# New places for the last three batches of a feed-forward chain that runs inside an attention, in an eight-core Trainium2 kernel

## The chip, the cores and the metric

The kernel runs on the eight cores of one Trainium2 chip. Each core has eight of the 64 batches and all weights, and no core waits for another. The metric is the device time of the slowest core, in microseconds (us); a median of several executions is compared.

## The reference, cut to what matters

Four layers, each a cross-attention and a feed-forward block, both added to x. The change touches the end of layer 3 only. Its feed-forward block works on a layer-normalised x of 128 tokens by 128 features per batch:

```
def fp4_quant_dequant(x):                      # blocks of 16 along the last dim
    scale = max(max(abs(xb)) / 6, 1e-12)
    return GRID[searchsorted(MID, abs(xb / scale))] * sign(xb) * scale

def fp4_linear(x, w): return einsum('bsk,nk->bsn', quant(x), quant(w))

x = x + L3_xattn(ctx, mask, layernorm(x))      # 16 heads, 77 + 128 keys
x = x + fp4_linear(silu(fp4_linear(layernorm(x), w_gate)) * fp4_linear(layernorm(x), w_up), w_down)   # 128 -> 352 -> 128
```

## The kernel before

Every engine executes one list of instructions in program order, and semaphores join the engines. The program is built from eight phases (attention and feed-forward of four layers). Phase 6 is the attention of layer 3: eight batches of four steps (G = 4), each step one group of four heads, numbered i = 0 to 31, and three steps 32 to 34 that drain the pipeline. In step 32 come the sums of the last head group (reciprocal L539, normalisation of the probabilities L542) and the addition of batch 6's attention output (L507); in step 34 comes the addition of batch 7's (L507).

Phase 7, `quantised`, is a guest of phase 6. Its work per batch is a chain in which every operation waits for the one before by a semaphore `chain`:

- STATS, MOMENTS on VectorE (L1735, L1737), VARIANCE, ROOT on GpSimd (L1754, L1756), NORMED on VectorE (L1739)
- QX to QX+9, ten small steps that quantise the normalised x (L1506 to L1526), on VectorE, with QX+6 to QX+9 on GpSimd for all batches but the last
- XT (transpose, TensorE L1771), XT_OUT (copy, ScalarE L1792), GATE (product, L1773), TANH (ScalarE L1794), SILU (VectorE L1741), UP (product, L1778), H (VectorE L1743). For batches 6 and 7 UP comes straight behind GATE and TANH behind UP
- QH to QH+9, the ten steps that quantise the hidden values (352 wide), on VectorE
- HT (three transposes, L1781), HT_OUT (two copies, L1797, L1798), Y (product, L1784), ADDED (addition to x, L1745)

Three sets of buffers serve the chains: batch 7 has its own, the others use two in turn. Where each operation of batch b stands in the program is given by tables of pairs (step, gap): the operation is issued in step 4 b + 8 + step, in that numbered gap of the host's step. VectorE has six gaps in a step, TensorE four, ScalarE three, GpSimd two. Steps from 35 on have no host. So "(-1, 0)" of batch 7 is step 35, gap 0, "(1, 3)" of batch 6 is step 33, gap 3, and "(4, 5)" of batch 5 is step 32, gap 5. In a gap VectorE issues the lower batch first, TensorE the higher one.

Whatever waits at the head of an engine's list holds all that is behind it. The order in the code is the order of work.

Text names an operation with its batch: SILU5 is SILU of batch 5, QX7+4 the fifth quantising step of batch 7's x. add6 and add7 are the two attention additions of L507, out7 the product of L234 ahead of add7.

Of the kernel before, what the change touches and what calls it, by code (L numbers as in the profile page):

```python
# [74 lines left out]
class Turns:  # L75
# [14 lines left out]
    def before(self, b, i):  # L90
        return self.count[(b, i)]
# [3 lines left out]
def attention(k, z, phase, me, prev, sb, sem):  # L95
    nc = k.nc
    layer = {0: 0, 2: 1, 6: 3}[phase]
    C, S, NB = z.c, z.s, z.nb
    G = {0: 2, 1: 2, 3: 4}[layer]
# [21 lines left out]
    XT = TURNS.index(("xt", 0))  # L121
# [463 lines left out]
    def vector_step(dve, i):  # L585
        b, g = divmod(i, G)
        if i == G * NB + 2:
            add_out(dve, NB - 1, before(NB + 1, 0))
            for gap in range(6 if guest else 0):
                guest.vector(dve, i, gap)  # L590
            return
        in_slot(b, g, 0, evacuate_dve)
        behind = 0 < i <= G * NB
        if behind and (layer == 3 or b == NB):
            for part in range(3):
                sums(dve, b, g, i, part)
# [36 lines left out]
        if guest:
            guest.vector(dve, i, 3)
        dve.wait_ge(peak_done, FREED * (i + 1))
        if FUSED:
            nc.vector.tensor_scalar(minus_peak[:, :], peak[:, :], -SCALE, None, ALU.mult).then_inc(shifted, 1)  # L637
        else:
            nc.vector.tensor_tensor(heads_of(p, NK), heads_of(raw, NK),
                                    peak[:, :].rearrange("p (r s) -> p r s", r=2).unsqueeze(3).to_broadcast([S, 2, SL, NK]),  # L640
                                    ALU.subtract).then_inc(shifted, 1)
        if layer == 0:

            if behind:
                sums(dve, b, g, i, 0)
                sums(dve, b, g, i, 1)
            in_slot(b, g, 2, evacuate_dve)
        in_slot(b, g, 3, evacuate_dve)
        if guest:
            guest.vector(dve, i, 4)  # L650
        if b + 2 < NB:
            if g < LN:
                norm_parts[g](dve, b + 2)
            if g == G - 1:
                norm_end(dve, b + 2)
        if guest:
            guest.vector(dve, i, 5)
# [983 lines left out]
def quantised(k, z, phase, me, prev, sb, sem):  # L1641
    nc = k.nc
    NB, F = z.nb, z.f
# [16 lines left out]


    vector_at, tensor_at, scalar_at, pool_at = ([dict(x) for _ in range(NB)] for x in (VECTOR_AT, TENSOR_AT, SCALAR_AT, POOL_AT))
    vector_at[NB - 3] |= {SILU: (4, 5), H: (5, 0), QH: (5, 1), QH + 1: (5, 1), QH + 2: (5, 2), QH + 3: (5, 2), QH + 4: (5, 3), QH + 5: (5, 3),
                          QH + 6: (5, 4), QH + 7: (5, 4), QH + 8: (5, 5), QH + 9: (5, 5), ADDED: (7, 0)}
    tensor_at[NB - 3] |= {GATE: (4, 2), UP: (5, 0), HT: (6, 0), Y: (6, 3)}
    scalar_at[NB - 3] |= {HT_OUT: (6, 1)}
    vector_at[NB - 2] |= {STATS: (0, 2), MOMENTS: (0, 3), NORMED: (1, 0), QX: (1, 1), QX + 1: (1, 2), QX + 2: (1, 2), QX + 3: (1, 3), QX + 4: (1, 4),
                          QX + 5: (1, 5), SILU: (3, 1), H: (3, 2), QH: (3, 3), QH + 1: (3, 4), QH + 2: (3, 4), QH + 3: (3, 5), QH + 4: (3, 5),
                          QH + 5: (4, 0), QH + 6: (4, 0), QH + 7: (4, 1), QH + 8: (4, 2), QH + 9: (4, 3), ADDED: (5, 3)}
    tensor_at[NB - 2] |= {XT: (2, 2), GATE: (2, 3), UP: (2, 3), HT: (5, 0), Y: (5, 1)}  # L1670
    scalar_at[NB - 2] |= {XT_OUT: (2, 2), TANH: (3, 0), HT_OUT: (5, 0)}
    pool_at[NB - 2] |= {QX + 6: (1, 1), QX + 7: (1, 1), QX + 8: (1, 1), QX + 9: (1, 1)}
    vector_at[NB - 1] |= {STATS: (-2, 0), MOMENTS: (-2, 0), NORMED: (-2, 3), QX: (-2, 3), QX + 1: (-2, 4), QX + 2: (-2, 4), QX + 3: (-2, 5), QX + 4: (-2, 5),
                          QX + 5: (-1, 0), QX + 6: (-1, 1), QX + 7: (-1, 2), QX + 8: (-1, 3), QX + 9: (-1, 4), SILU: (0, 4), H: (0, 4), QH: (0, 5),
                          QH + 1: (0, 5), QH + 2: (1, 0), QH + 3: (1, 0), QH + 4: (1, 1), QH + 5: (1, 2), QH + 6: (1, 3), QH + 7: (1, 4), QH + 8: (1, 5),
                          QH + 9: (1, 5), ADDED: (2, 2)}
    tensor_at[NB - 1] |= {XT: (0, 0), GATE: (0, 1), UP: (0, 1), HT: (2, 0), Y: (2, 1)}
    scalar_at[NB - 1] |= {XT_OUT: (0, 0), TANH: (0, 1), HT_OUT: (2, 0)}
    pool_at[NB - 1] = {VARIANCE: (-2, 1), ROOT: (-2, 1)}

    three = lambda name, shape: [sb(f"{name}{i}", shape) for i in range(3)]
# [10 lines left out]
    def start(b):  # L1692
        return 4 * b + 8
# [411 lines left out]
```

## Time and profile before

| | us |
|---|---|
| median of 3 runs | 797.75 |
| other two runs | 797.39, 884.3 |
| time of the profiled execution | 796.74 |
| span of its slowest core (core 4) | 795.2 |
| spans of cores 0 to 7 | 785.1, 785.9, 786.9, 791.0, 795.2, 792.9, 791.2, 789.6 |
| TensorE busy in core 4 | 714.1 (90%) |
| VectorE busy in core 4 | 483.0 (61%) |

The profile follows the slowest core of one execution; times in it are counted from the span's start, and the profiled time is 1.54 us above the span. 884.3 is an execution in the chip's disturbed state and isn't used. The page cuts the span into 40 slices: TensorE is busy in nine tenths or more of most, and in seven, five and four tenths of the last three. The change lies in those, from 751 us on.

### The profile page before, as it was taken

Reading aid. Unit: us, or ns where it says so; the run is one execution under the profiler, and the core shown is the slowest. Engines: PE = TensorE matmul, PEld = TensorE weight load, DVE = VectorE, ACT = ScalarE, POOL = GpSimd, SP = SyncE. Lnnn points to the kernel's source line nnn. Section 1 sums busy time; section 2 is a strip of 40 time slices with the busy share of each in tenths; the row PEclk is TensorE's granted clock in tenths of the full one; section 3 lists DMA queues with packets and bytes.
Section 4 is the critical chain, followed back from the end, with each engine's and each line's share of the span. In section 5 each row is a group of like instructions: output and inputs, shape, how many; then the busy total and the mean of one; then the engine's idle time right before and its main releaser. Section 6 shows DMA issues by size and latency. Waiting matters only on the chain.

```text
span 795.2 us, 18390 instructions; the slowest of 8 cores (785.1 to 795.2 us)
## 1 busy us (share of the span) xinstructions
PE 714.1 (90%) x5769; PEld 601.6 (76%) x5769; DVE 483.0 (61%) x1381; ACT 384.8 (48%) x982; POOL 132.9 (17%) x218
## 2 busy tenths in 40 slices
PE   4998999999999799999999996997999999999754
PEld 2776999877887799998888784775877767776632
DVE  2898467698888576764343434762445656765544
ACT  2676333265665422224334332544777767766510
POOL 3210242200000122111000004641002111201110
PEclk9999799999999999999999998999999999999885
DMA  6940000000000020000000000000000000000000
GB/s 162 317 175 2 2 1 2 2 1 1 2 1 2 2 107 2 3 1 2 1 2 1 2 1 2 1 1 2 1 2 2 1 2 8 2 1 8 1 8 7
DMA packets 4373, 16.72 MB, mean 21 GB/s; under 512 B 684, under 2 KB 3309, under 8 KB 3514
## 3 DMA queue, kind: packets, MB, share of 16 engines
q1 hardware_dynamic: 4138, 15.48, 6.1%
q8 instruction: 51, 0.84, 0.4%
q14 instruction: 40, 0.33, 0.1%
q10 hardware_dynamic: 144, 0.08, 0.0%
HBM read 15.03 MB, written 0.52 MB: 20 GB/s over the span
## 4 chain that ended last, share of the span: by engine, by line
PE 68%; issue 11%; DVE 11%; ACT 5%; POOL 3%; DVEq 1%; DMA 0%; ACTq 0%; POOLq 0%
PE banks L1096 8%; PE banks L294 5%; PE banks L1108 4%; PE banks L773 4%; PE banks L234 4%; PE banks L816 3%; PE banks L216 3%; PE banks L223 3%; PE banks L272 2%; PE banks L220 2%; PE banks L317 2%; PE banks L1307 2%; PE banks L793 2%; PE banks L757 2%; PE banks L252 2%
## 5 line engine op out<-in xcount | busy, mean ns | idle before, releaser
L1096 PE MATMUL banks<-part_xn_t,w 128*128 128x128 f32 x768 | 103.7, 279 | 0.3 <-DVE part_h L1195 0.3
L1096 PEld LDWEIGHTS banks<-part_xn_t,w 128*128 128x128 f32 x768 | 95.3, 195 | 1.2 <-issue 1.2
L64 POOL TENSOR_SCALAR rstd<-moments 128x1 f32<-128x1 f32 x64 | 12.2, 190 | 467.1 <-DVE moments L58 466.8
L1108 PE MATMUL banks<-w,part_h 128*128 128x128 f32 x512 | 74.7, 279 | 0.1
L294 PE MATMUL banks<-constants,part_probs 128*77 128x128 f32 (+1 forms) x512 | 74.6, 282 | 0.2 <-issue 0.2
L294 PEld LDWEIGHTS banks<-constants,part_probs 128*77 128x77 f32 (+1 forms) x512 | 62.1, 151 | 9.8 <-issue 8.0
L1108 PEld LDWEIGHTS banks<-w,part_h 128*128 128x128 f32 x512 | 64.8, 192 | 1.0 <-issue 0.2
L628 DVE TENSOR_REDUCE part_peak<-banks 128x4 f32<-128x820 f32 (+1 forms) x48 | 44.8, 933 | 30.5 <-PE banks L272 26.1
L987 POOL TENSOR_TENSOR r_ex<-constants,r_shifted 128x8 f32<-128x8 f32 (+1 forms) x24 | 50.0, 2082 | 77.7 <-DVE r_shifted L983 77.7
L1208 DVE SCALAR_TENSOR_TENSOR x_all<-banks,part_gates,x_all 128x128 f32<-128x128 f32 x128 | 44.4, 347 | 21.7 <-PE banks L1108 16.5
L463 ACT ACTIVATE part_probs<-banks,part_minus_peak 128x205 f32<-128x205 f32 x128 | 53.3, 433 | 3.4 <-DVE part_minus_peak L637 3.4
L1159 ACT ACTIVATE part_silu<-banks 128x256 f32<-128x256 f32 x64 | 24.5, 382 | 52.4 <-PE banks L1096 46.1
L434 ACT ACTIVATE part_probs_t<-banks 77x512 f32<-77x512 f32 x64 | 37.9, 592 | 21.7 <-PE banks L294 21.5
L542 DVE TENSOR_TENSOR part_probs<-part_probs,part_recip 128x820 f32<-128x820 f32 (+1 forms) x48 | 45.1, 939 | 3.4
L440 ACT ACTIVATE part_probs_t<-banks 77x512 f32<-77x512 f32 (+1 forms) x64 | 37.9, 593 | 8.7 <-PE banks L294 8.7
L66 POOL TENSOR_TENSOR rstd<-rstd,constants 128x1 f32<-128x1 f32 x64 | 37.2, 581 | 10.1 <-POOL rstd L64 0.9
L816 PEld LDWEIGHTS banks<-v,part_probs_t 78*128 78x128 f32 x256 | 32.2, 192 | 7.4 <-issue 7.4
L272 PE MATMUL banks<-part_k_t,part_q_t 64*128 64x205 f32 x256 | 32.5, 373 | 0.0
L816 PE MATMUL banks<-v,part_probs_t 78*128 78x65 f32 x256 | 32.2, 269 | 0.0
L539 DVE RECIPROCAL part_recip<-part_total 128x8 f32<-128x8 f32 (+1 forms) x64 | 12.0, 187 | 33.2 <-ACT part_probs L463 31.1
L321 PE MATMUL banks<-part_probs_t,part_v 77*64 77x128 f32 x256 | 28.8, 293 | 3.5 <-ACT part_probs_t L440 3.4
L450 ACT ACTIVATE w<-banks 128x256 f32<-128x256 f32 x32 | 12.3, 383 | 38.6 <-PE banks L322 38.6
(238 smaller groups left out, 1576.5 us busy)
## 6 DMA issues: line engine op xcount, KB each, us to landing
w<-in_w SPq DMA_DIRECT2D x1, 3076.0 KB, 25.8
w<-in_w SPq DMA_DIRECT2D x1, 2064.0 KB, 15.9
w<-in_w SPq DMA_DIRECT2D x1, 2060.0 KB, 15.3
w<-in_w SPq DMA_DIRECT2D x1, 2049.5 KB, 30.2
w<-in_w SPq DMA_DIRECT2D x1, 2049.0 KB, 9.0
w<-in_w SPq DMA_DIRECT2D x1, 1160.0 KB, 32.4
x_all<-in_x SPq DMA_DIRECT2D x4, 128.0 KB, 11.3
out_x<-x_all SPq DMA_DIRECT2D x4, 128.0 KB, 1.7
```

Of the source, the lines that this page charges most:

```text
L272: last = nc.tensor.matmul(score[:, r, c * NK:(c + 1) * NK], q_t[par][rows, ch * S:(ch + 1) * S], k_t[par][rows, ch * NK:(ch + 1) * NK], st ...
L294: last = nc.tensor.transpose(pt[part][0:height, j * 128:(j + 1) * 128], p[:, r, keys], k.ident)
L434: nc.scalar.activation(probs_t[0:C, 0, :], pt[0][0:C, :], ACT.Copy).then_inc(t0_free, 1)
L440: nc.scalar.activation(probs_t[0:height, 1, :], pt[1][0:height, :], ACT.Copy).then_inc(t1_free, 1)
L463: last = nc.scalar.activation(p[:, r, c * NK:(c + 1) * NK], score[:, r, c * NK:(c + 1) * NK], ACT.Exp, bias=minus_peak[:, h:h + 1], scale= ...
L542: nc.vector.tensor_tensor(p, p, recip[0][:, :].rearrange("p (r s) -> p r s", r=2).unsqueeze(3).to_broadcast([S, 2, SL, NK]), ALU.mult).the ...
L628: nc.vector.tensor_reduce(peak[:, :].rearrange("p (r s) -> p r s", r=2), heads_of(raw, NK), AX, ALU.max).then_inc(peak_done, 1)
L816: last = nc.tensor.matmul(pv[:, r, c * VD:(c + 1) * VD], probs_t[gg][:, r, c * S:(c + 1) * S], v[vp][:, gg * HG + 2 * c + r, :], start=Tru ...
L987: self.nc.gpsimd.tensor_tensor(self.ex, self.k.euler[:, 0:1].to_broadcast([128, self.e]), self.shifted, ALU.pow).then_inc(self.r.ex_ready, 1)
L1096: last = nc.tensor.matmul(up[n % UPS][:, j * 128:(j + 1) * 128], w_in[:, col:col + 128], xn_t[b % 2][:, :], start=True, stop=True)
L1108: last = nc.tensor.matmul(down[m % 2][:, i * 128:(i + 1) * 128], h[m % 4][:, (2 * i + c) * 128:(2 * i + c + 1) * 128], w_out[:, (u * PER + ...
L1208: nc.vector.scalar_tensor_tensor(out=row, in0=down[m % 2][:, i * 128:(i + 1) * 128], scalar=gates[bb % 2][:, e:e + 1], in1=row, op0=ALU.mu ...
```

## The change

In the three drain steps and behind them, operations of batches 5, 6 and 7 get other places:

- Step 32, VectorE: the last reciprocal and normalisation (L539, L542) are issued ahead of add6 instead of behind it.
- Batch 6: NORMED and QX to QX+3 move from step 33 to step 32 (gap 4), ahead of SILU5; QX+4 and QX+5 to step 33, gap 0, ahead of H5. GpSimd's QX+6 to QX+9 stand behind ROOT6 in step 32. XT moves ahead of out7, GATE and UP ahead of Y5. SILU and H move from step 35 to 34, its QH steps from 35 and 36 to 34 and 35.
- Batch 7: NORMED from step 34, gap 3 to gap 2. QX+1 to QX+9 are spread over steps 34 and 35, between the steps of batch 6's hidden values. From XT to ADDED everything is a step earlier in number.
- Batch 5: UP is behind the second probability transposes of step 33 instead of ahead of them, its QH steps are shifted by up to one gap, and ADDED goes from step 35 to step 34, gap 5.
- The program ends a step earlier.

No instruction is added or removed.

```diff
-        in_slot(b, g, 0, evacuate_dve)
+        last_sums_first = layer == 3 and i == G * NB
+        if not last_sums_first:
+            in_slot(b, g, 0, evacuate_dve)
         behind = 0 < i <= G * NB
...
+        if last_sums_first:
+            in_slot(b, g, 0, evacuate_dve)
         in_slot(b, g, 1, evacuate_dve)
...
-    vector_at[NB - 3] |= {SILU: (4, 5), H: (5, 0), QH: (5, 1), QH + 1: (5, 1), QH + 2: (5, 2), QH + 3: (5, 2), QH + 4: (5, 3), QH + 5: (5, 3),
-                          QH + 6: (5, 4), QH + 7: (5, 4), QH + 8: (5, 5), QH + 9: (5, 5), ADDED: (7, 0)}
-    tensor_at[NB - 3] |= {GATE: (4, 2), UP: (5, 0), HT: (6, 0), Y: (6, 3)}
+    vector_at[NB - 3] |= {SILU: (4, 5), H: (5, 1), QH: (5, 1), QH + 1: (5, 2), QH + 2: (5, 2), QH + 3: (5, 3), QH + 4: (5, 3), QH + 5: (5, 4),
+                          QH + 6: (5, 4), QH + 7: (5, 4), QH + 8: (5, 5), QH + 9: (5, 5), ADDED: (6, 5)}
+    tensor_at[NB - 3] |= {GATE: (4, 2), UP: (5, 2), HT: (6, 0), Y: (6, 2)}
...
-    vector_at[NB - 2] |= {STATS: (0, 2), MOMENTS: (0, 3), NORMED: (1, 0), QX: (1, 1), QX + 1: (1, 2), QX + 2: (1, 2), QX + 3: (1, 3), QX + 4: (1, 4),
-                          QX + 5: (1, 5), SILU: (3, 1), H: (3, 2), QH: (3, 3), QH + 1: (3, 4), QH + 2: (3, 4), QH + 3: (3, 5), QH + 4: (3, 5),
-                          QH + 5: (4, 0), QH + 6: (4, 0), QH + 7: (4, 1), QH + 8: (4, 2), QH + 9: (4, 3), ADDED: (5, 3)}
-    tensor_at[NB - 2] |= {XT: (2, 2), GATE: (2, 3), UP: (2, 3), HT: (5, 0), Y: (5, 1)}
-    scalar_at[NB - 2] |= {XT_OUT: (2, 2), TANH: (3, 0), HT_OUT: (5, 0)}
-    pool_at[NB - 2] |= {QX + 6: (1, 1), QX + 7: (1, 1), QX + 8: (1, 1), QX + 9: (1, 1)}
+    vector_at[NB - 2] |= {STATS: (0, 2), MOMENTS: (0, 3), NORMED: (0, 4), QX: (0, 4), QX + 1: (0, 4), QX + 2: (0, 4), QX + 3: (0, 4), QX + 4: (1, 0),
+                          QX + 5: (1, 0), SILU: (2, 3), H: (2, 4), QH: (2, 5), QH + 1: (3, 0), QH + 2: (3, 0), QH + 3: (3, 1), QH + 4: (3, 2),
+                          QH + 5: (3, 3), QH + 6: (3, 3), QH + 7: (3, 4), QH + 8: (3, 5), QH + 9: (3, 5), ADDED: (4, 4)}
+    tensor_at[NB - 2] |= {XT: (1, 3), GATE: (2, 1), UP: (2, 1), HT: (3, 3), Y: (4, 0)}
+    scalar_at[NB - 2] |= {XT_OUT: (1, 2), TANH: (2, 2), HT_OUT: (3, 2)}
+    pool_at[NB - 2] |= {QX + 6: (0, 1), QX + 7: (0, 1), QX + 8: (0, 1), QX + 9: (0, 1)}
...
-    vector_at[NB - 1] |= {STATS: (-2, 0), MOMENTS: (-2, 0), NORMED: (-2, 3), QX: (-2, 3), QX + 1: (-2, 4), QX + 2: (-2, 4), QX + 3: (-2, 5), QX + 4: (-2, 5),
-                          QX + 5: (-1, 0), QX + 6: (-1, 1), QX + 7: (-1, 2), QX + 8: (-1, 3), QX + 9: (-1, 4), SILU: (0, 4), H: (0, 4), QH: (0, 5),
...
-    tensor_at[NB - 1] |= {XT: (0, 0), GATE: (0, 1), UP: (0, 1), HT: (2, 0), Y: (2, 1)}
-    scalar_at[NB - 1] |= {XT_OUT: (0, 0), TANH: (0, 1), HT_OUT: (2, 0)}
+    vector_at[NB - 1] |= {STATS: (-2, 0), MOMENTS: (-2, 0), NORMED: (-2, 2), QX: (-2, 2), QX + 1: (-2, 3), QX + 2: (-2, 4), QX + 3: (-2, 5), QX + 4: (-1, 0),
+                          QX + 5: (-1, 1), QX + 6: (-1, 2), QX + 7: (-1, 3), QX + 8: (-1, 4), QX + 9: (-1, 4), SILU: (0, 0), H: (0, 1), QH: (0, 1),
...
+                          QH + 9: (0, 5), ADDED: (1, 2)}
+    tensor_at[NB - 1] |= {XT: (-1, 0), GATE: (-1, 2), UP: (-1, 2), HT: (1, 0), Y: (1, 1)}
+    scalar_at[NB - 1] |= {XT_OUT: (-1, 0), TANH: (-1, 1), HT_OUT: (1, 0)}
...
-    me.heads, me.steps = 0, start(NB - 1) + 3 - HOST_STEPS
+    me.heads, me.steps = 0, start(NB - 1) + 2 - HOST_STEPS
```

## Rows read from the trace of the kernel before

**Rows 1.** Timeline of VectorE, core 4: start, duration, engine, line, operation, tiles

```profile
753.45 0.29 DVE L507 TENSOR_TENSOR x_all<-x_all,banks 128x128 f32<-128x128 f32 x1 [2.41 <-PE banks L234]
...
755.25 0.18 DVE L1737 BATCH_NORM_AGGREGATE part_moments<-part_stats 128x2 f32<-128x6 f32 x1
757.74 0.52 DVE L1741 SCALAR_TENSOR_TENSOR part_silu<-part_silu,banks 128x352 f32<-128x352 f32 x1 [2.31 <-ACT part_silu L1794]
759.35 0.52 DVE L1743 SCALAR_TENSOR_TENSOR part_h<-banks,part_silu 128x352 f32<-128x352 f32 x1 [1.08 <-PE banks L1778]
...
764.64 0.53 DVE L1526 TENSOR_TENSOR part_hq<-part_qh_ratio,part_qh_scale 128x352 f32<-128x352 f32 x1
...
765.22 0.28 DVE L507 TENSOR_TENSOR x_all<-x_all,banks 128x128 f32<-128x128 f32 x1
...
766.00 0.18 DVE L1737 BATCH_NORM_AGGREGATE part_moments<-part_stats 128x2 f32<-128x6 f32 x1
769.30 0.34 DVE L1739 TENSOR_SCALAR part_xn<-x_all,part_moments,part_rstd 128x128 f32<-128x128 f32 x1 [3.11 <-POOL part_rstd L1756]
...
771.00 0.29 DVE L1515 TENSOR_TENSOR part_qx_ratio<-part_xn,part_qx_inverse 128x128 f32<-128x128 f32 x1
...
773.92 0.51 DVE L1741 SCALAR_TENSOR_TENSOR part_silu<-part_silu,banks 128x352 f32<-128x352 f32 x1
...
776.29 0.23 DVE L1526 TENSOR_TENSOR part_xq<-part_qx_ratio,part_qx_scale 128x128 f32<-128x128 f32 x1
...
779.55 0.53 DVE L1526 TENSOR_TENSOR part_hq<-part_qh_ratio,part_qh_scale 128x352 f32<-128x352 f32 x1
781.71 0.52 DVE L1741 SCALAR_TENSOR_TENSOR part_silu<-part_silu,banks 128x352 f32<-128x352 f32 x1 [1.64 <-ACT part_silu L1794]
782.34 0.53 DVE L1743 SCALAR_TENSOR_TENSOR part_h<-banks,part_silu 128x352 f32<-128x352 f32 x1
...
787.34 0.52 DVE L1526 TENSOR_TENSOR part_hq<-part_qh_ratio,part_qh_scale 128x352 f32<-128x352 f32 x1
```

**Rows 2.** Timeline of TensorE, core 4, same columns

```profile
758.41 0.83 PE L1778 MATMUL banks<-w,part_xq_t 128*128 128x352 f32 x2 [1.01 <-DVE part_silu L1741]
...
760.62 0.45 PE L321 MATMUL banks<-part_probs_t,part_v 77*64 77x128 f32 x4 [0.94 <-ACT part_probs_t L440]
...
762.37 2.02 PE L234 MATMUL banks<-w 128*128 128x128 f32 x16 [0.62 <-ACT w L450]
765.32 0.52 PE L1781 MATMUL banks<-constants,part_hq 128*128 128x128 f32 x3 [0.93 <-DVE part_hq L1526]
768.10 0.30 PE L1771 MATMUL banks<-constants,part_xq 128*128 128x128 f32 x1 [2.27 <-POOL part_xq L1526]
768.92 1.51 PE L1773 MATMUL banks<-w,part_xq_t 128*128 128x352 f32 x2 [0.52 <-ACT part_xq_t L1792]
...
772.00 1.49 PE L1784 MATMUL banks<-w,part_hq_t 128*128 128x128 f32 x6
776.77 0.45 PE L1771 MATMUL banks<-constants,part_xq 128*128 128x128 f32 x1 [3.29 <-DVE part_xq L1526]
...
779.54 1.51 PE L1778 MATMUL banks<-w,part_xq_t 128*128 128x352 f32 x2 [0.29 <-PE banks L1773]
```

**Rows 3.** Timeline of GpSimd, core 4, same columns

```profile
755.93 0.56 POOL L1756 TENSOR_TENSOR part_rstd<-part_rstd,constants 128x1 f32<-128x1 f32 x1
765.47 0.64 POOL L1520 TENSOR_SCALAR part_qx_magic<-part_qx_magic 128x128 f32<-128x128 f32 x1 [8.97 <-DVE part_qx_magic L1518]
...
768.27 0.56 POOL L1756 TENSOR_TENSOR part_rstd<-part_rstd,constants 128x1 f32<-128x1 f32 x1
```

**Rows 4.** Timeline of TensorE, core 0: UP of batch 5, GATE of batch 6

```profile
748.95 0.83 PE L1778 MATMUL banks<-w,part_xq_t 128*128 128x352 f32 x2 [1.01 <-DVE part_silu L1741]
...
759.46 0.90 PE L1773 MATMUL banks<-w,part_xq_t 128*128 128x352 f32 x2 [0.52 <-ACT part_xq_t L1792]
```

**Rows 5.** Busy time by stretch, core 4; granted TensorE clock is third from the end

```profile
769.00:770.00 1.00, 1.00 (x2) 0.40 (x2) 0.60 (x2) 0.00 (x0) 0.00 (x0) 0.50 0.02 8
```

More of the change, by code:

```diff
@@ L1670, in quantised @@
-    tensor_at[NB - 2] |= {XT: (2, 2), GATE: (2, 3), UP: (2, 3), HT: (5, 0), Y: (5, 1)}
-    scalar_at[NB - 2] |= {XT_OUT: (2, 2), TANH: (3, 0), HT_OUT: (5, 0)}
-    pool_at[NB - 2] |= {QX + 6: (1, 1), QX + 7: (1, 1), QX + 8: (1, 1), QX + 9: (1, 1)}
-    vector_at[NB - 1] |= {STATS: (-2, 0), MOMENTS: (-2, 0), NORMED: (-2, 3), QX: (-2, 3), QX + 1: (-2, 4), QX + 2: (-2, 4), QX + 3: (-2, 5), QX + 4: (-2, 5),
-                          QX + 5: (-1, 0), QX + 6: (-1, 1), QX + 7: (-1, 2), QX + 8: (-1, 3), QX + 9: (-1, 4), SILU: (0, 4), H: (0, 4), QH: (0, 5),
-                          QH + 1: (0, 5), QH + 2: (1, 0), QH + 3: (1, 0), QH + 4: (1, 1), QH + 5: (1, 2), QH + 6: (1, 3), QH + 7: (1, 4), QH + 8: (1, 5),
-                          QH + 9: (1, 5), ADDED: (2, 2)}
@@ new lines, in quantised @@
+    tensor_at[NB - 2] |= {XT: (1, 3), GATE: (2, 1), UP: (2, 1), HT: (3, 3), Y: (4, 0)}
[3 more added lines that the diff above has]
+                          QX + 5: (-1, 1), QX + 6: (-1, 2), QX + 7: (-1, 3), QX + 8: (-1, 4), QX + 9: (-1, 4), SILU: (0, 0), H: (0, 1), QH: (0, 1),
+                          QH + 1: (0, 2), QH + 2: (0, 2), QH + 3: (0, 3), QH + 4: (0, 3), QH + 5: (0, 3), QH + 6: (0, 4), QH + 7: (0, 4), QH + 8: (0, 5),
+                          QH + 9: (0, 5), ADDED: (1, 2)}
```

## The prediction

> **What bounds the kernel now.** I read the spans of the cores first, then the page's 40 slices, then the chain of waits, and then the timeline of each engine over the last 45 us. Up to 751 us TensorE is full and nothing changes there, so only the tail is open. In it no engine is full: each waits for another, and the order of the instructions decides. What the tail costs is the same everywhere: from the start of UP5 to the end of the span core 4 takes 795.2 - 758.41 = 36.8 us [rows 2] and core 0 785.1 - 748.95 = 36.2 us [rows 4]. So a shift of the tail in core 4 is a shift of the metric.
>
> The end is set by batch 7. From the start of XT7 (776.77 [rows 2]) to the span's end are 18.43 us: copy, GATE7, UP7, TANH7, SILU7, the hidden quantisation, HT7, Y7, the addition, the store. In that stretch every operation follows its own predecessor and nothing of another batch stands in the way for long. So I need only the new start of XT7, called X; the new span is X + 18.43.
>
> Three waits put XT7 at 776.77 in the old order. NORMED7 stands 3.11 us idle for ROOT7 [rows 1], and ROOT7 is late (768.27 [rows 3]) because GpSimd first had to do QX6+6 to QX6+9, from 765.47. The steps QX7+5 on stand behind ADDED5, which waits for Y5 (772.00 + 1.49 [rows 2]), which stands behind GATE6 and UP6, which wait for XT6 (768.10), idle 2.27 us for GpSimd's xq. So batch 6's late xq holds batch 7 by two ways.
>
> **The change, part by part.**
>
> *Sums ahead of add6.* add6 waits 2.41 us for its product [rows 1]; the reciprocal and the normalisation now lie in that wait. add6 stays at 753.45, and its successors come 1.0 us earlier, since the normalisation was issued between add6 and STATS6. Cost nothing. TensorE takes the normalised probabilities only once its products of step 32 are through, so nothing else moves.
>
> *Batch 6's x.* Delays of an unhindered chain: addition to MOMENTS 766.00 - 765.22 = 0.78 [rows 1], MOMENTS to ROOT 755.93 - 755.25 = 0.68 [rows 1, 3], ROOT to NORMED 769.30 - 768.27 = 1.03 [rows 1, 3]; together 2.49. NORMED6 starts at 753.45 + 2.49 = 755.94 instead of behind H5 (759.35). NORMED to QX+4 takes 771.00 - 769.30 = 1.70, so QX6+3 is done by about 757.5. SILU5, now behind these five, waited for TANH5 till 757.74 [rows 1]; it stays there with some 0.2 us to spare. This is the narrowest cover of the change: VectorE's head waits at NORMED6, and behind it stand SILU5, H5, the QH5 steps, add7.
>
> QX6+4 comes behind SILU5 at about 758.2, QX6+5 0.4 later, and both lie in the 1.08 us wait of H5 for UP5 [rows 1]. GpSimd starts 0.38 behind QX6+5, at about 758.95, and XT6 comes 768.10 - 765.47 = 2.63 later [rows 2, 3]: XT6 at 761.6, was 768.10.
>
> *TensorE in steps 33 and 34.* UP5 now stands behind the second transposes; those wait for nothing later than 757 and end before 758.4, so UP5 keeps 758.41 and the last value product comes a little before its old 760.62 [rows 2]. XT6 now stands ahead of out7. out7 was ready at about 761, so TensorE waits till 761.6 for XT6, then does out7 at 761.7, 0.7 before the old 762.37 [rows 2]; it is done at 763.7. The wait is hidden: add7 stands behind QH5+9 in VectorE's list.
>
> *Batch 5's hidden values.* Unhindered, H to QH+9 is 787.34 - 782.34 = 5.00 [rows 1]. H5 at 759.35 gives QH5+9 at 764.35 (was 764.64, with steps of batch 6 in between); HT5 0.68 later, at 765.0 (765.32 - 764.64 [rows 1, 2]); add7 0.45 later, at 764.8 (was 765.22). out7's end at 763.7 leaves 1.1 us of cover.
>
> *Batch 7's x.* GpSimd is free now: NORMED7 = 764.8 + 2.49 = 767.3, QX7 at 767.7. It was 769.30.
>
> *Batch 6's products.* GATE6 follows HT5 at 765.4, xq_t having been ready since 762.3. TensorE's clock decides the rest. At full clock such a pair takes 0.83 (UP5), at half clock 1.51 [rows 2]; in core 4 the granted clock was 0.50, that is 1.2 GHz, in the stretch with the old GATE6 [rows 5], after an idle time of 2.3 us and one of 0.93 with a short piece between. Core 0 had most of GATE6 fast (0.90 [rows 4]), and it is the one whose tail is 0.6 shorter. In the new order TensorE's largest gaps between 758.4 and GATE6 are about 1.3 and 1.3 us, and GATE6 and UP6 come without a gap behind HT5, which was fast even in the old order. I take full clock: GATE6 765.4 to 766.25, UP6 766.5 to 767.3, SILU6 0.66 behind UP6's end (781.71 - 779.54 - 1.51 [rows 1, 2]) = 768.0. VectorE is through QX7 at the same moment. At half clock: UP6 at 767.2 (0.29 behind GATE6's end), ends at 768.7, SILU6 at 769.4.
> The Trainium skill (TensorE: Matmul & The Clock Gate, Part 1) says that the throttled clock is the default and that sustained activity releases it. By that rule the denser stretch should keep the fast clock longer, which is my case; the same rule makes batch 7's products slow in either order, as they were here (1.51), because TensorE idles some 5 us ahead of them.
>
> *SILU6 to XT7.* This is where part of the gain is given back. In the old order only QX7+6 to QX7+9 were left beside batch 6's hidden steps; QX7+9 came 2.37 behind SILU6 [rows 1]. Now QX7+1 to QX7+9 and ADDED5 lie between SILU6 and QH6+8. From SILU to QH+9 batch 6 took 779.55 - 773.92 = 5.63 with four such guests, batch 7 787.34 - 781.71 = 5.63 with none: four guests fit into the gaps for nothing. QX7+9 stands just ahead of QH6+8, that is some 0.63 + 0.2 ahead of QH6+9: 4.8 behind SILU6 if the other six are free as well, 4.8 + 6 x 0.29 = 6.5 if none is (none is longer than QX+4 [rows 1]). Placing them one by one behind their predecessors I come to 5.4. XT7 follows QX7+9 after 776.77 - 776.29 = 0.48 [rows 1, 2]. X = 768.0 + 5.4 + 0.5 = 773.9, with 773.3 and 775.0 as ends. ADDED5 asks for Y5, which follows UP6 at 767.2 and needs at most 1.5 [rows 2]; it is done before VectorE comes to it, at about 769.2. HT6, Y6 and ADDED6 keep their places relative to batch 7.
>
> **Sum.** Span 773.9 + 18.43 = 792.3, 2.9 under 795.2. Against the profiled execution's 796.74 that is 793.9; the median of the runs shown lies 1.0 above that execution, so I give 797.75 - 2.9 = 794.9. A measurement tells about 2%, 16 us here, from no change; the whole tail behind UP5 is 37 us, so this will count as no change.
>
> **Rivals.**
>
> *A: half clock for GATE6 and UP6.* SILU6 at 769.4, X = 775.3, gain 1.5: 796.25. For it: the old GATE6 was slow in core 4 and mostly fast in core 0, so the clock hangs on where its fall lands, and core 4 or another may be the slowest. Against it: the gaps ahead are shorter now. The two can mix (GATE6 fast, UP6 slow: gain 2.2).
>
> *B: VectorE's head waits at NORMED6.* Slower than before. If ROOT6 came more than 0.2 us later than reckoned, SILU5 would slip by the excess, and with it UP5, H5, add7 and HT5; all of the 2.9 us would be gone at 3.1 us of delay, and beyond that the kernel is slower, say 798.5 at 3.8. For it: five instructions in front of the operation that carries the chain. Against it: GpSimd is idle 8.97 us behind ROOT6 [rows 3] and has nothing ahead of it, and its own work there is 0.56.
>
> *C: the gaps of VectorE don't take the guests.* X at 775.0 at full clock (gain 1.8), 776.4 with A (gain 0.4): 797.4, no change at all. Against it: the 5.63 beside 5.63.
>
> *D: it does nothing.* If XT6 slipped past 762.7, out7, add7 and HT5 would follow it, since XT6 heads TensorE's list. GpSimd would have to take 3.7 instead of 2.6 us.
>
> **How the numbers follow.** Forecast 794.9: 0.55. A and mixtures: 0.25. C and D, gain under 1.5: 0.12. B: 0.04. More gain than 3.6: 0.04. Range for 8 in 10: the bounds of X with full clock give 794.3 to 796.0; A reaches 796.3; executions of one kernel differ by a few tenths of a percent, as 797.39 and 797.75 do, and the slowest core is decided ahead of the tail. So 792.8 to 797.8. Faster by over 2%: 0.01; slower by over 2%: 0.02; the rest within.
>
> **What would show it.** Right: add6 at its old distance from SILU5, QX6+3 done just ahead of SILU5, XT6 about 6.5 us earlier relative to UP5, ROOT7 straight behind MOMENTS7, GATE6 and UP6 behind HT5 at 0.83 each, ten guests between SILU6 and QH6+8, UP5 to XT7 15.5 us instead of 18.36, XT7 to the end still 18.4. Wrong: a wait of SILU5's successors for anything new, GATE6 at 1.51, QX7+9 more than 6 us behind SILU6, or a change ahead of UP5 larger than the whole gain, which no step of mine gives.

## The result, and the profile after

| | before | after |
|---|---|---|
| median of 10 runs each, us | 797.03 | 794.44 |
| time of the profiled execution | 796.74 | 794.28 |
| span of its slowest core | 795.2 (core 4) | 792.7 (core 0) |
| spans of cores 0 to 7 | in the table ahead | 792.7, 782.8, 788.0, 784.1, 782.8, 789.7, 788.9, 787.8 |

The ratio is 0.9968, with an interval of 0.9959 to 0.9977: 2.6 us less, between 1.8 and 3.3. It leaves out two executions of each kernel, of 811 to 884 us, in the chip's disturbed state. Forecast was 2.9 less and 794.9, counted from the 797.75 of the first three executions, which lies 0.7 above the median of ten. By the bound of 2% this is no change.

Lines of the code behind the diff moved by four: L1741 of before is L1745 now, L1778 is L1782. These are VectorE's rows (start, duration, engine, line, operation, tiles), core 0:

```profile
754.01 0.29 DVE L507 TENSOR_TENSOR x_all<-x_all,banks 128x128 f32<-128x128 f32 x1 [0.89 <-PE banks L234]
...
754.87 0.18 DVE L1741 BATCH_NORM_AGGREGATE part_moments<-part_stats 128x2 f32<-128x6 f32 x1
756.22 0.35 DVE L1743 TENSOR_SCALAR part_xn<-x_all,part_moments,part_rstd 128x128 f32<-128x128 f32 x1 [1.17 <-POOL part_rstd L1760]
...
757.66 0.17 DVE L1517 TENSOR_SCALAR part_qx_inverse<-part_qx_inverse 128x8 f32<-128x8 f32 x1
758.30 0.52 DVE L1745 SCALAR_TENSOR_TENSOR part_silu<-part_silu,banks 128x352 f32<-128x352 f32 x1 [0.48 <-ACT part_silu L1798]
...
759.91 0.53 DVE L1747 SCALAR_TENSOR_TENSOR part_h<-banks,part_silu 128x352 f32<-128x352 f32 x1 [0.55 <-PE banks L1782]
...
764.97 0.53 DVE L1530 TENSOR_TENSOR part_hq<-part_qh_ratio,part_qh_scale 128x352 f32<-128x352 f32 x1
765.41 0.28 DVE L507 TENSOR_TENSOR x_all<-x_all,banks 128x128 f32<-128x128 f32 x1
...
767.90 0.35 DVE L1743 TENSOR_SCALAR part_xn<-x_all,part_moments,part_rstd 128x128 f32<-128x128 f32 x1 [1.52 <-POOL part_rstd L1760]
768.35 0.29 DVE L1510 TENSOR_REDUCE part_qx_peak<-part_xn 128x8 f32<-128x128 f32 x1
768.55 0.51 DVE L1745 SCALAR_TENSOR_TENSOR part_silu<-part_silu,banks 128x352 f32<-128x352 f32 x1
...
773.82 0.29 DVE L1530 TENSOR_TENSOR part_xq<-part_qx_ratio,part_qx_scale 128x128 f32<-128x128 f32 x1
...
774.65 0.53 DVE L1530 TENSOR_TENSOR part_hq<-part_qh_ratio,part_qh_scale 128x352 f32<-128x352 f32 x1
779.27 0.52 DVE L1745 SCALAR_TENSOR_TENSOR part_silu<-part_silu,banks 128x352 f32<-128x352 f32 x1 [4.10 <-ACT part_silu L1798]
```

And TensorE's, same core:

```profile
755.46 0.83 PE L1777 MATMUL banks<-w,part_xq_t 128*128 128x352 f32 x2 [1.01 <-ACT part_xq_t L1796]
...
758.98 0.83 PE L1782 MATMUL banks<-w,part_xq_t 128*128 128x352 f32 x2 [0.58 <-DVE part_silu L1745]
...
762.16 0.30 PE L1775 MATMUL banks<-constants,part_xq 128*128 128x128 f32 x1 [1.28 <-POOL part_xq L1530]
762.39 2.02 PE L234 MATMUL banks<-w 128*128 128x128 f32 x16
765.64 0.52 PE L1785 MATMUL banks<-constants,part_hq 128*128 128x128 f32 x3 [1.22 <-DVE part_hq L1530]
766.00 0.76 PE L1777 MATMUL banks<-w,part_xq_t 128*128 128x352 f32 x2
767.01 0.83 PE L1782 MATMUL banks<-w,part_xq_t 128*128 128x352 f32 x2 [0.26 <-PE banks L1777]
...
774.36 0.45 PE L1775 MATMUL banks<-constants,part_xq 128*128 128x128 f32 x1 [5.85 <-DVE part_xq L1530]
```

The reader is to see, first, that UP5 is where it was: it follows GATE5 (755.46, L1777) by 3.52 us in both kernels. The operations after it have moved. From UP5 (758.98), XT6 comes after 3.18 us (9.69 before [rows 2]), NORMED7 after 8.92 (10.89 before), SILU6 after 9.57 (15.51 before [rows 1, 2]), XT7 after 15.38 (18.36 before). XT7 to the end is 18.34, was 18.43. GATE6 and UP6 take 0.76 and 0.83 where the old GATE6 took 1.51 [rows 2], and the clock was granted in full there (third column from the end; compare [rows 5]), and at half, 1.2 GHz, again at XT7:

```profile
766.00:768.00 2.00, 1.74 (x9) 1.00 (x8) 0.37 (x3) 0.60 (x3) 0.76 (x2) 1.00 0.00 0
...
774.00:775.00 1.00, 0.45 (x1) 0.18 (x1) 0.90 (x3) 0.10 (x1) 0.00 (x0) 0.50 0.00 0
```

So the gain, but for 0.1 us, lies between UP5 and XT7. I use one measure from here on, the *tail*: the span of a core less the start of its GATE5. It leaves out what happens ahead of the change, where the cores differ by up to 10 us for other reasons (GATE5 starts between 745.4 and 755.5 in the changed kernel's execution). For the two traces, over all eight cores: before 40.26 to 40.32 in five and 39.6 to 39.7 in three, after 37.23 to 37.38 in all. That is 2.2 to 3.1 us less, by which cores are set side by side.

### The profile page after: what moved, and what is told of

The parts are those of the page before. It is cut to its first block, busy times and chain, and to the rows that moved or that the text cites. A ratio compares the mean times of both kernels' runs of the same rounds, so it can differ in the third digit from the quotient of the medians.

```text
span 792.7 us, 18390 instructions; the slowest of 8 cores (782.8 to 792.7 us)
## 1 busy us (share of the span) xinstructions
PE 712.5 (90%) x5769; PEld 601.2 (76%) x5769; DVE 483.7 (61%) x1381; ACT 384.7 (49%) x982; POOL 132.9 (17%) x218
## 4 chain that ended last, share of the span: by engine, by line
PE 67%; DVE 12%; issue 11%; ACT 5%; POOL 3%; DVEq 1%; DMA 0%; POOLq 0%; ACTq 0%
PE banks L1100 8%; PE banks L294 5%; PE banks L1112 4%; PE banks L777 4%; PE banks L234 4%; PE banks L820 3%; PE banks L216 3%; PE banks L223 3%; PE banks L220 2%; PE banks L272 2%; PE banks L317 2%; PE banks L1311 2%; PE banks L797 2%; PE banks L761 2%; PE banks L252 2%
## 5 line engine op out<-in xcount | busy, mean ns | idle before, releaser
L1212 DVE SCALAR_TENSOR_TENSOR x_all<-banks,part_gates,x_all 128x128 f32<-128x128 f32 x128 | 44.4, 347 | 22.0 <-PE banks L1112 16.9
L463 ACT ACTIVATE part_probs<-banks,part_minus_peak 128x205 f32<-128x205 f32 x128 | 53.3, 433 | 3.4 <-DVE part_minus_peak L641 3.4
L542 DVE TENSOR_TENSOR part_probs<-part_probs,part_recip 128x820 f32<-128x820 f32 (+1 forms) x48 | 45.1, 939 | 3.4
L440 ACT ACTIVATE part_probs_t<-banks 77x512 f32<-77x512 f32 (+1 forms) x64 | 37.9, 593 | 7.1 <-PE banks L294 7.0
L66 POOL TENSOR_TENSOR rstd<-rstd,constants 128x1 f32<-128x1 f32 x64 | 37.2, 581 | 10.1 <-POOL rstd L64 0.9
L539 DVE RECIPROCAL part_recip<-part_total 128x8 f32<-128x8 f32 (+1 forms) x64 | 12.0, 188 | 33.5 <-ACT part_probs L463 31.3
```

What stands on the lines that cost most here:

```text
L440: nc.scalar.activation(probs_t[0:height, 1, :], pt[1][0:height, :], ACT.Copy).then_inc(t1_free, 1)
L463: last = nc.scalar.activation(p[:, r, c * NK:(c + 1) * NK], score[:, r, c * NK:(c + 1) * NK], ACT.Exp, bias=minus_peak[:, h:h + 1], scale= ...
L542: nc.vector.tensor_tensor(p, p, recip[0][:, :].rearrange("p (r s) -> p r s", r=2).unsqueeze(3).to_broadcast([S, 2, SL, NK]), ALU.mult).the ...
L1212: nc.vector.scalar_tensor_tensor(out=row, in0=down[m % 2][:, i * 128:(i + 1) * 128], scalar=gates[bb % 2][:, e:e + 1], in1=row, op0=ALU.mu ...
```

## The experiments

Each edit stands on the kernel named. The table gives each run's tail over the eight cores of its one profiled execution, and starts behind GATE5 in its slowest core, worked out from the timelines as for the two kernels above. Ratios are against the kernel before, run beside each.

| kernel | tail | XT6 | GATE6 (its time) | SILU6 | XT7 | SILU7 | median us | ratio |
|---|---|---|---|---|---|---|---|---|
| before | 39.6 to 40.3 | 13.21 | 14.03 (1.51) | 19.03 | 21.88 | 26.82 | 797.03 | |
| after | 37.2 to 37.4 | 6.70 | 10.54 (0.76) | 13.09 | 18.90 | 23.81 | 794.44 | 0.9968 |
| e1_sums_only | 39.6 to 40.4 | 13.20 | 14.02 (1.51) | 19.03 | 21.88 | 26.82 | 796.81 | 1.0001 (0.9988 to 1.0014) |
| e2_places_only | 37.6 to 37.7 | 7.11 | 10.93 (0.76) | 13.49 | 19.29 | 24.20 | 794.0 | 0.9968 (0.9957 to 0.9980) |
| e3_x6_late | 42.6 to 42.7 | 13.51 | 14.47 (1.51) | 18.41 | 24.23 | 29.18 | 799.45 | 1.0049 (1.0024 to 1.0074) |
| e4_xt6_behind_out7 | 37.3 to 38.7 | 7.91 | 10.72 (1.38) | 14.52 | 20.34 | 25.25 | 794.91 | 0.9971 (0.9956 to 0.9986) |
| e5_busy_old_order | 37.5 to 38.4 | 13.22 | 14.04 (0.83) | 17.07 | 19.92 | 24.68 | 796.84 | 0.9980 (0.9958 to 1.0002) |
| e6_x7_first | 35.7 to 35.9 | 6.72 | 10.54 (0.76) | 16.22 | 16.55 | 22.28 | 792.87 | 0.9910 (0.9883 to 0.9937) |
| e7_x7_mixed | 35.2 to 35.4 | 6.71 | 10.54 (0.76) | 13.09 | 17.00 | 21.76 | 793.79 | 0.9909 (0.9879 to 0.9938) |
| e8_busy_tensor | 34.7 to 35.5 | 6.71 | 10.53 (0.76) | 13.09 | 18.90 | 22.30 | 793.36 | 0.9910 (0.9876 to 0.9944) |

The metric takes the slowest of eight cores, whose GATE5 wanders by microseconds between executions, so a difference of half a microsecond in the tail is plain in the traces and invisible in the ratios.

I call a *cover* the idle time in which a delay stays hidden.

**Sums alone.** On the kernel before, with only the first half of the diff:

```diff
+        last_sums_first = layer == 3 and i == G * NB
+        if not last_sums_first:
             in_slot(b, g, 0, evacuate_dve)
...
+        if last_sums_first:
+            in_slot(b, g, 0, evacuate_dve)
```

> The old places with only the last sums issued ahead of add6. Measured by the tail, from the start of GATE5 to the end of the span, in the slowest core: 40.3 us in the kernel before, 37.2 in the changed one. Theory (batch 6's quantised x holds the tail, so STATS6 a microsecond earlier gives nothing while NORMED6 stays behind H5): tail 40.3, time as before, 797.0. Rival (the sums' place itself gives a part, up to the microsecond by which STATS6 comes earlier): tail 39.3, time 796.

Seven cores have 40.3 to 40.4. One has 39.6, and in it GATE6 took 0.83. NORMED6 stays 4.9 behind GATE5, held by H5. The theory stands: STATS6 being earlier is worth nothing by itself.

**Places alone.** On the changed kernel:

```diff
-        last_sums_first = layer == 3 and i == G * NB
+        last_sums_first = False
```

> The new places with the last sums back behind add6. Theory (the cover of the five steps ahead of SILU5 is narrow): STATS6 comes 0.95 later, QX6+3 then ends some 0.3 behind TANH5 with its hand-over, SILU5 slips 0.5 and all behind it follows: tail 37.8 instead of 37.2, time 795.0. Rival 1 (the sums' place is worth nothing in the new order too): 37.2. Rival 2 (all of the delay comes through): 38.2.

VectorE, core 1; the row to compare is SILU5, which stood 0.48 us idle for TANH5 in the changed kernel and now waits for nothing:

```profile
753.21 0.29 DVE L507 TENSOR_TENSOR x_all<-x_all,banks 128x128 f32<-128x128 f32 x1 [2.35 <-PE banks L234]
...
757.79 0.17 DVE L1517 TENSOR_SCALAR part_qx_inverse<-part_qx_inverse 128x8 f32<-128x8 f32 x1
757.89 0.52 DVE L1745 SCALAR_TENSOR_TENSOR part_silu<-part_silu,banks 128x352 f32<-128x352 f32 x1
```

SILU5 is 3.24 behind GATE5 instead of 2.84, and the tail is longer by the same 0.4. NORMED6 starts 1.71 behind GATE5 there in every core; in the changed kernel it was 0.76 in two cores and 1.04 to 1.06 in six. So the delay of NORMED6, 0.95 or 0.65, is first eaten by a cover, of 0.55 us in the two cores and 0.25 in the six, and 0.4 comes through to the end in all. The theory stands, with 0.4 for 0.5: the two halves of the change belong together, and the first is worth 0.4 us once the second is there. The time can't tell it.

Why two places of NORMED6 in the changed kernel? In core 0 add6 stood 0.89 us idle for its product. In core 1 it follows the normalisation with no idle time, and the wait stands ahead of the reciprocal:

```profile
743.16 0.18 DVE L539 RECIPROCAL part_recip<-part_total 128x4 f32<-128x4 f32 x1 [1.02 <-ACT part_probs L463]
743.44 1.01 DVE L542 TENSOR_TENSOR part_probs<-part_probs,part_recip 128x820 f32<-128x820 f32 x1
744.37 0.28 DVE L507 TENSOR_TENSOR x_all<-x_all,banks 128x128 f32<-128x128 f32 x1
...
746.58 0.35 DVE L1743 TENSOR_SCALAR part_xn<-x_all,part_moments,part_rstd 128x128 f32<-128x128 f32 x1 [1.17 <-POOL part_rstd L1760]
```

add6 is 1.15 ahead of GATE5 (745.52) there, against 1.45 in core 0 and 1.44 in e2. The reciprocal stood 1.02 us idle for ScalarE's part of the sums (L463), where core 0 had 0.26, and came only 2.36 ahead of GATE5 instead of 3.64. So the sums hold add6 back by 0.3 in such cores, and the cover ahead of SILU5 takes that too.

**Batch 6's x late again.** On the changed kernel:

```diff
-    ... NORMED: (0, 4), QX: (0, 4), QX + 1: (0, 4), QX + 2: (0, 4), QX + 3: (0, 4), QX + 4: (1, 0), QX + 5: (1, 0),
+    ... NORMED: (1, 1), QX: (1, 1), QX + 1: (1, 2), QX + 2: (1, 2), QX + 3: (1, 3), QX + 4: (1, 4), QX + 5: (1, 5),
-    tensor_at[NB - 2] |= {XT: (1, 3), ...
+    tensor_at[NB - 2] |= {XT: (2, 1), ...
-    scalar_at[NB - 2] |= {XT_OUT: (1, 2), ...
+    scalar_at[NB - 2] |= {XT_OUT: (2, 1), ...
-    pool_at[NB - 2] |= {QX + 6: (0, 1), ...
+    pool_at[NB - 2] |= {QX + 6: (1, 1), ...
```

> The changed kernel with batch 6's NORMED and QX steps back in step 33 behind H5 (and XT6 with its copy between HT5 and GATE6), everything else in its new place. Theory (batch 6's early x carries the gain by two ways: GpSimd free for ROOT7, and GATE6 and UP6 early and at full clock): XT6 13.2 us behind GATE5, GATE6 and UP6 at half clock, SILU6 18.0 behind GATE5 instead of 13.1, and with QX7 still spread behind SILU6 the tail is 42.1, slower than before: 799. Rival 1 (only ROOT7's delay counts, 2.0): tail 39.2, 796.4. Rival 2 (same delay of the x, but the clock stays full): 40.7.

VectorE, core 1: NORMED7 waits for GpSimd again, as in [rows 1], and SILU6 now waits 2.98 us for TANH6, with nine QX7 steps behind it:

```profile
766.71 0.18 DVE L1741 BATCH_NORM_AGGREGATE part_moments<-part_stats 128x2 f32<-128x6 f32 x1
770.00 0.35 DVE L1743 TENSOR_SCALAR part_xn<-x_all,part_moments,part_rstd 128x128 f32<-128x128 f32 x1 [3.12 <-POOL part_rstd L1760]
...
773.71 0.52 DVE L1745 SCALAR_TENSOR_TENSOR part_silu<-part_silu,banks 128x352 f32<-128x352 f32 x1 [2.98 <-ACT part_silu L1798]
```

42.6 to 42.7 in every core, where 42.1 was expected, and slower than before by 0.5% in the time. Both delays that batch 6's late x makes are back, but only one of them counts: NORMED7's wait for ROOT7 ends before SILU6 has its table, and the 2.98 us of idle time behind it cover it. What holds the tail is SILU6, 5.3 later than in the changed kernel. Of that 3.9 are GATE6's start (14.47 for 10.54) and 1.4 its half clock together with UP6's, and 5.3 is what the tail lost. The rest of the change was left in, and without the early x it is 2.3 us slower than the order before: SILU6 to XT7 takes 5.8 us for the old 2.9, which is the price of QX7's steps behind SILU6.

**XT6 behind out7.** On the changed kernel:

```diff
-    tensor_at[NB - 2] |= {XT: (1, 3), ...
+    tensor_at[NB - 2] |= {XT: (2, 0), ...
-    scalar_at[NB - 2] |= {XT_OUT: (1, 2), ...
+    scalar_at[NB - 2] |= {XT_OUT: (2, 0), ...
```

> The changed kernel with XT6 and its copy behind out7 instead of ahead of it. Theory (out7 has 1 us of cover under batch 5's hidden steps, XT6 is not needed until HT5 is through): tail 37.2, no change, 794.4. Rival (the place of XT6 ahead of out7 is what makes GATE6 early): GATE6 0.8 to 1.1 later, tail 38.1 to 38.3.

TensorE, core 4, the slowest:

```profile
754.96 0.83 PE L1777 MATMUL banks<-w,part_xq_t 128*128 128x352 f32 x2 [1.01 <-ACT part_xq_t L1796]
...
761.01 2.02 PE L234 MATMUL banks<-w 128*128 128x128 f32 x16 [0.63 <-ACT w L450]
762.87 0.27 PE L1775 MATMUL banks<-constants,part_xq 128*128 128x128 f32 x1
765.13 0.76 PE L1785 MATMUL banks<-constants,part_hq 128*128 128x128 f32 x3 [1.99 <-DVE part_hq L1530]
765.68 1.38 PE L1777 MATMUL banks<-w,part_xq_t 128*128 128x352 f32 x2
767.32 1.50 PE L1782 MATMUL banks<-w,part_xq_t 128*128 128x352 f32 x2 [0.26 <-PE banks L1777]
```

The theory fell, and the rival's reason with it. HT5 begins 10.2 behind GATE5 as in the changed kernel and GATE6 right behind it, 10.54 in six cores, so XT6's place doesn't set GATE6's start. But the tail is 37.3 in one core, 37.5 to 37.9 in five, and 38.7 in two. What differs is the clock: out7 now begins 0.9 earlier, TensorE idles 0.63 ahead of out7 instead of 1.28 ahead of XT6 and 1.99 ahead of HT5 instead of 1.22, and in seven of eight cores the clock fell between HT5 and UP6. UP6 takes 0.83 in the core with 37.3, 1.12 to 1.51 in those with 37.5 to 37.9, and in the other two GATE6 is slow as well. This is rival A of the prediction in the flesh, at the prices it gave: 0.7 for one product, 1.4 for both. The changed kernel has neither in any core, nor has any core of e2, e6, e7 and e8, which keep XT6 ahead of out7: 0.76 and 0.83 in all 40. XT6 ahead of out7 looked like a move for batch 6's sake; what it did was to delay out7, with a longer gap ahead and a shorter one behind. That the longer gap ahead of HT5 brings the fall is the likely reading, not shown apart from the rest.

**TensorE busy in the old order.** On the kernel before, 18 transposes of the identity into an unused PSUM bank, just ahead of XT6; they are extra and nothing reads them:

```diff
+        if (b, op) in WARM:                      # WARM = {(NB - 2, XT): 18}
+            for signal, value in prev.released[7]:
+                pe.wait_ge(signal, value)
+            for _ in range(WARM[b, op]):
+                nc.tensor.transpose(k.psum[:, 7, 0:128], k.ident, k.ident)
         before_op(pe, b, op)
```

> The kernel before, with 18 further transposes of the identity into an unused bank of PSUM, issued ahead of XT6, where TensorE idled 2.3 us; nothing of the order is changed. Their results are used by nothing. Theory (the old order paid for its idle time with the clock of GATE6, UP6 and Y5, not only with the waits): GATE6 and UP6 at 0.83, Y5 done 2 us earlier, and QX7+5 to XT7 follow it: tail 38.4 instead of 40.3, time 795.1; of the 3.1 us that the change gave in the tail some 1.9 then belong to the clock. Rival (the clock is down there whatever TensorE does, or Y5 does not carry batch 7): 40.3.

TensorE, core 5:

```profile
755.43 0.83 PE L1780 MATMUL banks<-w,part_xq_t 128*128 128x352 f32 x2 [1.00 <-ACT part_xq_t L1799]
...
766.20 2.13 PE L1767 MATMUL banks<-constants 128*128 128x128 f32 x18
768.65 0.30 PE L1778 MATMUL banks<-constants,part_xq 128*128 128x128 f32 x1 [0.32 <-POOL part_xq L1526]
769.47 0.83 PE L1780 MATMUL banks<-w,part_xq_t 128*128 128x352 f32 x2 [0.52 <-ACT part_xq_t L1799]
770.55 0.83 PE L1785 MATMUL banks<-w,part_xq_t 128*128 128x352 f32 x2 [0.26 <-PE banks L1780]
```

VectorE at ADDED5, which stands ahead of QX7+5 and waits for Y5. In core 4 of the kernel before:

```profile
773.59 0.29 DVE L1745 TENSOR_TENSOR x_all<-x_all,banks 128x128 f32<-128x128 f32 x1 [2.30 <-PE banks L1784]
```

In core 5 here:

```profile
772.16 0.29 DVE L1745 TENSOR_TENSOR x_all<-x_all,banks 128x128 f32<-128x128 f32 x1 [0.32 <-PE banks L1791]
```

Seven cores have 38.2 to 38.4, as the theory says, and one 37.5, in which GATE7 was fast too. XT6 and GATE6 begin where they did; the speed of GATE6, UP6 and Y5 changed. NORMED7 still stands 3.1 us idle for ROOT7, and yet ADDED5, SILU6 and XT7 all come 2.0 earlier behind GATE5: in the old order ROOT7's wait was hidden behind Y5's. So 1.9 to 2.1 of the 3.1 us between the slow cores of before and the changed kernel can be had without any move, and the order is worth another 1.1. The ratio, 0.9980, agrees with 1.9 us (0.9976) and can't exclude nothing.

**Batch 7's x first, and mixed.** On the changed kernel: all QX7 steps into step 34, gap 2, ahead of SILU6:

```diff
-    QX: (-2, 2), QX + 1: (-2, 3), QX + 2: (-2, 4), QX + 3: (-2, 5), QX + 4: (-1, 0), QX + 5: (-1, 1), QX + 6: (-1, 2), ...
+    QX: (-2, 2), QX + 1: (-2, 2), QX + 2: (-2, 2), ... QX + 9: (-2, 2),
```

> The changed kernel with all of batch 7's QX steps ahead of SILU6, none of batch 6's hidden steps between them. Theory (putting the two batches' steps side by side gives back 2.4 us of XT7): XT7 16.5 us behind GATE5 instead of 18.9; batch 6's hidden steps then end at 22.3 and hold SILU7, which stands behind them, at 22.2 instead of 23.8: tail 35.7. Rival (the hidden steps of batch 6 are what counts, the x steps are free where they are): tail 37.2 or more.

VectorE, core 4: QX7+9, SILU6, and then QH6+9 with SILU7 close behind and no idle time between them:

```profile
773.06 0.29 DVE L1530 TENSOR_TENSOR part_xq<-part_qx_ratio,part_qx_scale 128x128 f32<-128x128 f32 x1
773.27 0.51 DVE L1745 SCALAR_TENSOR_TENSOR part_silu<-part_silu,banks 128x352 f32<-128x352 f32 x1
...
778.89 0.53 DVE L1530 TENSOR_TENSOR part_hq<-part_qh_ratio,part_qh_scale 128x352 f32<-128x352 f32 x1
779.33 0.51 DVE L1745 SCALAR_TENSOR_TENSOR part_silu<-part_silu,banks 128x352 f32<-128x352 f32 x1
```

35.7 to 35.9 for 35.7. XT7 gains 2.4 us (16.55 for 18.90) and 1.5 of it arrives, since SILU7 has batch 6's steps ahead of it. The other takes SILU6 behind QX7 (QX+1 to QX+4 in gap 3, the rest in gap 4, so that H6 comes behind QX7+4):

> As the run with all QX7 steps first, but SILU6 stands behind QX7 and H6 behind QX7+4, in the latencies between dependent steps. Theory: XT7 0.5 later than with all of them first (16.9), batch 6's hidden steps done 0.8 earlier, SILU7 at 21.8: tail 35.2. Rival (the full price of the two steps comes on XT7, nothing is won at SILU7): 35.9.

VectorE, core 5, QX7+9, QH6+9 and SILU7:

```profile
775.08 0.29 DVE L1530 TENSOR_TENSOR part_xq<-part_qx_ratio,part_qx_scale 128x128 f32<-128x128 f32 x1
...
779.86 0.53 DVE L1530 TENSOR_TENSOR part_hq<-part_qh_ratio,part_qh_scale 128x352 f32<-128x352 f32 x1
780.38 0.52 DVE L1745 SCALAR_TENSOR_TENSOR part_silu<-part_silu,banks 128x352 f32<-128x352 f32 x1
```

35.2 to 35.4 for 35.2, XT7 at 17.0 for 16.9. The two versions beat the changed kernel by some 1.5 and 1.9 us of tail in every core.

**TensorE busy ahead of batch 7's products.** On the changed kernel, the same extra transposes, 44 ahead of XT7 and 28 ahead of HT7.

> The changed kernel with 44 further transposes of the identity ahead of XT7 and 28 ahead of HT7, into an unused bank of PSUM; their results are used by nothing. Theory (batch 7's products run at half clock only because TensorE idles ahead of them): GATE7, UP7 at 0.83 and Y7 at about 0.9, SILU7 1.55 earlier, HT7 and Y7 another 1.0: tail 34.6. Rival (the clock falls all the same, so that the extra transposes take 0.22 us each and push XT7 back by some 4 us): 41.

TensorE, core 4, one of the four cores with 35.5:

```profile
772.54 0.83 PE L1784 MATMUL banks<-w,part_xq_t 128*128 128x352 f32 x2 [0.52 <-ACT part_xq_t L1803]
773.63 0.83 PE L1789 MATMUL banks<-w,part_xq_t 128*128 128x352 f32 x2 [0.26 <-PE banks L1784]
...
774.30 0.79 PE L1792 MATMUL banks<-constants,part_hq 128*128 128x128 f32 x3
775.87 1.62 PE L1795 MATMUL banks<-w,part_hq_t 128*128 128x128 f32 x6 [0.79 <-ACT part_hq_t L1809]
777.29 5.12 PE L1771 MATMUL banks<-constants 128*128 128x128 f32 x28
782.25 0.49 PE L1792 MATMUL banks<-constants,part_hq 128*128 128x128 f32 x3
```

GATE7 and UP7 are fast in all cores (UP7 0.83 to 0.90), and SILU7 comes 1.5 earlier. Four cores have 34.7, as expected. In the other four the clock fell during HT6, Y6 took 1.62, the 28 transposes took 5.1 us instead of 3.2, and HT7 came 0.8 later, behind them; the last products were still fast. The theory stands, and where the clock has fallen ahead of them 28 are too many.

What wasn't run: the mixed order together with the busy TensorE. From e7 and e8 I should expect that SILU7 then waits for QH6+9, so that the two gains don't add in full. That is argued, not shown.

On times: the medians of the last three kernels lie 0.6 to 1.6 us under the changed kernel's 794.44; their ratios of 0.991 come out lower than the tails say (4.5 to 5.6 us, 0.993 to 0.994), which their intervals allow, and the kernel before was slower beside them (median 798.72). That each of them beats the kernel before is shown by the time; that they beat the changed kernel is shown by the tail.

## Why the prediction was right, and where it was off

- *Only the tail counts.* Right. UP5 did not move in the tail's own time (3.52 behind GATE5 in both), and XT7 to the end is 18.34 for a forecast 18.43.
- *Sums ahead of add6 cost nothing, STATS6 1.0 earlier.* STATS6 is 0.46 behind add6 instead of 1.41, worth 0 alone and 0.4 us with the rest (e1, e2). That they cost nothing missed in six cores of the changed kernel, where add6 comes 0.3 later. The prediction set 1.3 us of sums against 2.41 us of idle time, read in core 4 alone, and didn't ask when the sums' own input comes: the reciprocal there waits 1.02 us for ScalarE. The next cover hid it.
- *Cover of 0.2 us ahead of SILU5, the narrowest.* 0.25 in six cores, 0.55 in two. Two errors met: NORMED6 is 2.21 behind add6, not 2.49, since it follows ROOT6's start by 0.67 and not by the 1.03 that I took from NORMED7; and in six cores add6 is 0.3 late.
- *XT6 6.5 earlier against UP5.* It was 6.51. *out7 0.7 earlier.* It was 0.55 (3.41 behind UP5 for 3.96), and it stayed hidden. *add7 0.42 earlier.* It was 0.38 (6.43 behind UP5 for 6.81).
- *NORMED7 at UP5 + 8.9.* 8.92; ROOT7 is no longer behind GpSimd's QX6 steps.
- *GATE6 and UP6 at full clock, SILU6 at UP5 + 9.6.* 9.57, in all eight cores.
- *QX7+9 5.4 behind SILU6.* It was 5.27. The extra steps did take part of the gap away, as reckoned, and e6 shows what the spreading costs: 2.4 us of XT7.
- *X at UP5 + 15.5.* 15.38, so the tail fell by 3.07 from core 4 of before for a forecast 2.9. The metric fell by 2.6 of it. Three of eight cores of before had tails of 39.6 to 39.7, so not every slowest core had 3.1 to gain; that this is the whole difference is not shown, for its interval holds 2.9 as well.
- *Three waits put XT7 at 776.77; batch 6's late xq holds batch 7 by two ways.* Wrong in one way and incomplete in the other. ROOT7's 3.11 us were hidden: QX7+4 was through at 771.29, and ADDED5 stood another 2.30 us idle for Y5. e5 bears it out, since XT7 came 2.0 earlier with ROOT7 as late as ever. The second way, by Y5, held the tail, but I told it as one of waits and used the clock only as a condition of the new order. e5 takes 1.9 to 2.1 us out of the old order with nothing moved: GATE6, UP6 and Y5 ran at half clock. In the new order the clock for GATE6 and UP6 is worth 1.4 (e4), so its share of the 3.1 us depends on which of the two is changed first. The sum came out right since it went by SILU6's new start, with full clock for GATE6 and UP6, and not by the old waits. NORMED7's earlier start did matter there: it ended just ahead of SILU6.
- *XT6 ahead of out7.* I called its wait hidden and gave it no worth. It is what keeps the clock up in this order: with XT6 behind out7 the tail is up to 1.5 us longer (e4). Here a step of the prediction missed, though it needed no correction in the sum.
- *Rival A* had the right prices (0.7 and 1.4) and didn't happen in the changed kernel. *B* (VectorE's head at NORMED6) didn't happen; SILU5 stayed 2.84 behind GATE5. *C* didn't happen, as the gaps of VectorE took most of the guests; neither did *D*, as GpSimd brought XT6 in 2.64 us for an expected 2.63.
- The Trainium skill (TensorE: Matmul & The Clock Gate, Part 1) has the throttled clock as the default that activity releases. e5 and e8 agree: products behind added work took 0.83, the same products behind the idle time 1.51.

## What to carry to other kernels

In a tail where every engine waits for another, walk the chain from row to row with the spacing of dependent and of independent instructions; that gave the starts of XT6, NORMED7, SILU6 and XT7 here within 0.15 us. Of several waits on the way to one instruction ask which ends last: ROOT7's 3.11 us cost nothing in the old order. Price every idle gap of TensorE twice, as a wait and as the clock of the products behind it, and before you move an instruction that nothing needs early, look at the gap it fills. Where two chains shared an engine here, the later batch's steps first was worth more than an even spread, up to the point where the earlier batch's steps hold the later one's next visit to that engine.

## What the runs showed of the hardware

- A gap of 1.99 us instead of 1.22 ahead of three transposes was followed by a fall of the clock within them or the next two products in seven of eight cores (e4), against none of 40 in the five executions with the shorter gap; the gap of 0.63 or 1.28 us ahead of out7 changed with it. The cores of one execution differ in it though they run the same instructions: 1.38 or 0.76 for the same GATE6.
- In e8 the clock fell during HT6 in four cores and not in the other four, with the same instructions ahead of it; what places the fall stays open.
- VectorE's NORMED starts 0.67 us behind the start of GpSimd's power for batch 6 and 1.03 behind it for batch 7, in every core of the changed kernel, with the same two instructions of 0.56 and 0.35; why is open.
- Two VectorE steps of independent chains start as near as 0.10 us to each other (757.79 and 757.89 in e2) though the first takes 0.17, while dependent ones of 0.52 are 0.63 apart.
- Extra transposes of the identity cost 0.11 to 0.12 us each at full clock (44 in 4.97, 18 in 2.13) and 0.18 in the cores where the clock had fallen ahead of them (28 in 5.12).
